# A four-stage block on eight groups of sequences: one ScalarE table for Exp and Ln, asked for only behind a Silu, with the order of the work made anew

## The chip, the cores and the metric

The kernel runs on one core of a Trainium2 chip. The metric is the device time of one execution in microseconds. Before the change three runs took 1175.41, 1177.56 and 1177.67 us, a median of 1177.56.

## What is computed

32 sequences of 128 tokens with 128 features pass through four layers. Cut to what matters:

```python
# cond: a mixture of 8 small experts (2 of them weighted per token) and a shared one
scores = softmax(logits); y = (leaky(x @ w_gate) * (x @ w_up)) @ w_down
# attn: layer norm, short convolution, selective scan over the tokens with 16 states a channel
u     = silu(conv(u) + conv_b)
delta = softplus(dt @ dt_proj_w + dt_proj_b)
A     = -exp(A_log)
h     = exp(delta * A) * h + delta * B * u          # one step per token
y     = sum(h * C) + u * D
x     = x + (mixed + (y * silu(res)) @ out_proj_w)
# cond2: attention on the new x, 16 heads, causal and key mask, bias, a null key
out   = layernorm((softmax(sim + bias) @ v) @ Wo)
# ffn: 15 experts, 3 weighted per token, and a shared one
x     = x + shared(out) + routed(out)
```

Softplus is computed as Ln(1 + Exp(.)), and 1/sqrt(var + eps) of the layer norms as Exp(-0.5 Ln(var + eps)). So ScalarE (ACT) needs Exp, Ln and Silu; its other work (copies, Prelu, Relu, Identity) asks for no load of its own.

## The kernel before

The sequences are worked in eight groups of four (512 tokens). A group goes through five stages: `mix` (router, five pairs of gate and up products, the sum `moe`, the first norm), `pre` (convolution products `u0`, `u1`, their Silus `su0`, `su1`, the gates `r0`, `r1`, the rows B and C `bc`, the step products `d`, the softplus `sp`, the product `du`), `scan` (16 states), `att` and `ffn`.

The order of the work is a text, `ORDER`: 1347 items `stage.item/group`, interleaving the stages of several groups. Each of the five engines walks this one list and issues, in its order, its own part of each item. So an engine that waits holds up whatever stands behind in the list for it, and a new list changes every engine's order at once. The list also fixes which of four PSUM banks (`work`) each product gets: the banks rotate over the uses in list order, and PE claims one only when the use four places earlier is released.

One state `s` of a group's scan: POOL makes `b{s}` (L657, `du` times a row of B that SP has loaded to all partitions), ACT makes the decays `a{s}` (two Exps, L814), DVE scans (`h{s}`, two halves, L1116), PE broadcasts the row of C (`c{s}`, L1354), DVE multiplies it in (`r{s}`, L1122) and POOL adds it up (L667). When the 16th state is read, DVE applies the gate (`att.end`, L1138).

The softplus of a group: PE's two products `d0`, `d1`; DVE adds the bias and clamps (L1092); ACT runs, for each half, Exp (L791) and Ln (L793), each waiting for the one before; DVE takes the maximum with the unclamped value, which it reads again from PSUM (L1097), and this releases the banks of `d0` and `d1`; then `du` (L1104), without which POOL's `b0` cannot start.

Tables on ACT: an instruction needs its function in the loaded table. `preload_act_table_set` asks for a table by name, here for the one with both Exp and Ln; it stands once at the program's start (L679) and behind each `r1` (L776). Where a function is missing from the table loaded at that point, a load of a table with it is put ahead of the instruction; for Exp and for Ln these are two different tables, neither of which holds the other. Such a load shows in the profile at the line of the instruction that needed it.

Other lines spoken of: L717 and L719 are Ln and Exp of a layer norm, L767 the Silus `su0` and `su1`, L774 the Silus `r0` and `r1`, L1189 DVE's step of the experts, which multiplies in their weights, L1273 the plain products on PE.

Of the kernel before, what the change touches and what calls it, by code (L numbers as in the profile page):

```python
# [59 lines left out]
class WorkBanks:  # L60
# [21 lines left out]
    scan.a12/0 scan.c11/0 scan.h12/0 pre.bc/1 scan.a13/0 scan.r11/0 pre.d/1 scan.c12/0 scan.b14/0 scan.r12/0
    scan.h13/0 scan.c13/0 scan.b15/0 scan.r13/0 scan.a14/0 scan.c14/0 scan.h14/0 scan.r14/0 scan.a15/0 scan.c15/0
    scan.h15/0 scan.r15/0 pre.sp/1 mix.m1/2 scan.c0/1 scan.a0/1 att.end/0 pre.du/1 mix.m2/2 scan.rows/1 att.op/0
    scan.skip/1 scan.b0/1 scan.b1/1 att.norm/0 scan.h0/1 pre.r1/1 scan.r0/1 scan.b2/1 mix.m3/2 att.xn2T/0 scan.a1/1
    att.q0/0 scan.b3/1 scan.c1/1 scan.h1/1 scan.r1/1 att.mask/0 att.q1/0 att.q2/0 att.q3/0 scan.a2/1 att.q4/0
# [10 lines left out]
    scan.r15/1 pre.r1/2 pre.du/2 mix.m2/3 mix.m3/3 att.end/1 att.mask/1 att.T3/0 scan.b0/2 scan.a0/2 scan.h0/2
    att.V3/0 scan.skip/2 att.op/1 scan.b1/2 att.norm/1 att.W3/0 scan.c0/2 scan.a1/2 att.xn2T/1 ffn.norm/0 scan.b2/2
    scan.r0/2 scan.h1/2 att.q0/1 att.q1/1 scan.b3/2 att.q2/1 ffn.xfT/0 att.q3/1 scan.a2/2 scan.c1/2 ffn.lgD/0 att.q4/1
    scan.h2/2 ffn.z15/0 ffn.router/0 scan.r1/2 scan.a3/2 att.q5/1 att.q6/1 att.q7/1 mix.m4/3 scan.h3/2 mix.xT/4  # L100
    att.k/1 att.v/1 att.S0/1 scan.c2/2 ffn.cwD/0 scan.r2/2 scan.a4/2 scan.b4/2 att.S1/1 ffn.acc-1/0 ffn.e0/0 scan.c3/2
    scan.b5/2 scan.r3/2 att.P0/1 scan.h4/2 mix.moe/3 scan.a5/2 scan.c4/2 ffn.e1/0 mix.xy/3 att.N0/1 scan.r4/2 ffn.e2/0
    ffn.e3/0 scan.h5/2 att.P1/1 ffn.e4/0 ffn.e5/0 scan.c5/2 mix.norm/3 att.T0/1 scan.a6/2 att.V0/1 scan.b6/2 att.N1/1
    scan.r5/2 scan.b7/2 scan.h6/2 att.S2/1 scan.c6/2 scan.a7/2 mix.xnT/3 scan.b8/2 att.T1/1 scan.r6/2 att.S3/1
    ffn.e6/0 att.P2/1 att.W0/1 scan.h7/2 scan.b9/2 scan.c7/2 ffn.e7/0 ffn.e8/0 scan.r7/2 ffn.e9/0 scan.b10/2 scan.c8/2
    scan.a8/2 att.P3/1 scan.h8/2 ffn.e10/0 scan.r8/2 mix.lgA/4 ffn.e11/0 mix.router/4 scan.a9/2 pre.u0/3 ffn.e12/0
# [5 lines left out]
    mix.m2/4 ffn.fin/0 scan.c0/3 mix.m3/4 att.end/2 pre.r0/3 scan.b0/3 att.V3/1 scan.b1/3 scan.h0/3 pre.r1/3 scan.b2/3
    att.op/2 scan.skip/3 att.norm/2 att.W3/1 mix.m4/4 att.xn2T/2 ffn.norm/1 scan.a1/3 att.q0/2 scan.r0/3 att.q1/2
    scan.h1/3 ffn.xfT/1 scan.a2/3 scan.b3/3 scan.h2/3 att.q2/2 att.q3/2 ffn.lgD/1 scan.a3/3 att.q4/2 att.q5/2 att.q6/2
    scan.h3/3 ffn.router/1 scan.c1/3 att.q7/2 att.mask/2 scan.r1/3 att.k/2 scan.a4/3 att.v/2 att.S0/2 ffn.z15/1
    scan.b4/3 ffn.cwD/1 scan.c2/3 scan.r2/3 att.S1/2 ffn.acc-1/1 scan.b5/3 att.P0/2 scan.c3/3 scan.r3/3 mix.moe/4
# [12 lines left out]
    ffn.xfT/2 att.q2/3 scan.a2/4 ffn.lgD/2 scan.b3/4 scan.h2/4 att.q3/3 att.mask/3 scan.c1/4 att.q4/3 ffn.router/2
# [147 lines left out]
def mixture_block_kernel(nc, A, out):  # L277
# [6 lines left out]
    with ExitStack() as ctx:  # L284
# [391 lines left out]
        @block.scalar  # L676
        def _(act):
            copy = ACT.Copy
            act.preload_act_table_set("natural_log_exp_and_others")  # L679
            flat = conv_t[:].rearrange("p k h m -> p (k h m)")  # L680

            copies = {
# [77 lines left out]
            def pre(item, g, out_of):  # L760
# [743 lines left out]
```

## Time and profile before

| | |
|---|---|
| median of three runs | 1177.56 us |
| profiled execution | 1176.46 us |
| its span, first to last instruction | 1174.3 us |
| PE matmul busy | 968.9 us (83%) |
| DVE busy | 924.6 us (79%) |
| ACT busy | 767.4 us (65%) |
| POOL busy | 736.6 us (63%) |
| mean granted TensorE clock | 0.919 of full speed |

An engine's busy time is the sum of its instructions' time. A wait is idle time of an engine, put down to the instruction whose end released it. The span is that of the instructions; the execution's own time is 2.2 us more. Lines are those of the kernel before.

### The profile page before, as it was taken

Reading aid. Unit: us, or ns where it says so; the run is one execution under the profiler, and the core shown is the slowest. Engines: PE = TensorE matmul, PEld = TensorE weight load, DVE = VectorE, ACT = ScalarE, POOL = GpSimd, SP = SyncE. Lnnn points to the kernel's source line nnn. Section 1 sums busy time; section 2 is a strip of 40 time slices with the busy share of each in tenths; the row PEclk is TensorE's granted clock in tenths of the full one; section 3 lists DMA queues with packets and bytes.
Section 4 is the critical chain, followed back from the end, with each engine's and each line's share of the span. In section 5 each row is a group of like instructions: output and inputs, shape, how many; then the busy total and the mean of one; then the engine's idle time right before and its main releaser. Section 6 shows DMA issues by size and latency. Waiting matters only on the chain. (4 is left out here: it accounts for less than half of the span.)

```text
span 1174.3 us, 17078 instructions
## 1 busy us (share of the span) xinstructions
PE 968.9 (83%) x5420; PEld 612.9 (52%) x5420; DVE 924.6 (79%) x1689; ACT 767.4 (65%) x1993; POOL 736.6 (63%) x318
## 2 busy tenths in 40 slices
PE   4874768668899879988998889979988888779988
PEld 2522225424566546654575457545664656546756
DVE  2548878788899799987898799978997788966424
ACT  1365467778677767776776877776777677546720
POOL 1138876788396766786486757975678758951300
PEclk9866758788999899998999999989999999989989
DMA  6221111011123113311122112311232112302113
GB/s 159 62 64 50 40 54 40 28 45 33 45 82 109 47 47 99 102 46 51 53 81 82 58 45 83 100 64 48 61 94 83 44 60 71 101 12 83 55 32 122
DMA packets 64127, 77.29 MB, mean 66 GB/s; under 512 B 13574, under 2 KB 31918, under 8 KB 64038
## 3 DMA queue, kind: packets, MB, share of 16 engines
q1 hardware_dynamic: 64038, 76.20, 21.5%
q8 instruction: 44, 0.72, 0.3%
q14 instruction: 45, 0.37, 0.1%
HBM read 73.58 MB, written 2.61 MB: 65 GB/s over the span
## 5 line engine op out<-in xcount | busy, mean ns | idle before, releaser
L667 POOL TENSOR_TENSOR y_sum<-y_sum,chain 128x1024 f32<-128x1024 f32 x128 | 303.4, 2370 | 197.3 <-DVE chain L1122 187.3
L657 POOL TENSOR_TENSOR chain<-du,b_wide 128x1024 f32<-128x1024 f32 x128 | 306.4, 2402 | 42.7 <-DVE du L1104 34.7
L1116 DVE TENSOR_TENSOR_SCAN chain<-decay,chain 128x512 f32<-128x512 f32 x256 | 297.6, 1205 | 20.1 <-ACT decay L814 10.3
L865 ACT ACTIVATE sc<-sc,neg_max 128x129 f32<-128x129 f32 x512 | 197.8, 389 | 15.2 <-DVE neg_max L1130 15.2
L814 ACT ACTIVATE decay<-delta,a_neg 128x508 f32<-128x508 f32 x256 | 169.1, 684 | 57.9 <-DVE chain L1116 57.5
L673 POOL TENSOR_TENSOR sc<-sc,den 128x2048 f32<-128x2048 f32 x32 | 116.3, 3638 | 94.3 <-DVE den L1167 94.3
L1433 PEld LDWEIGHTS ffn_sum<-f_w,fh 128*128 128x128 f32 x960 | 128.3, 198 | 83.4 <-DVE fh L1189 42.1
L1122 DVE TENSOR_TENSOR chain<-chain,c_wide 128x1024 f32<-128x1024 f32 x128 | 154.9, 1210 | 13.3 <-PE c_wide L1354 12.0
L1433 PE MATMUL ffn_sum<-f_w,fh 128*128 128x128 f32 x960 | 134.3, 285 | 14.8 <-DVE fh L1189 14.6
L1189 DVE SCALAR_TENSOR_TENSOR fh<-work,f_nb,cw_wide 128x512 f32<-128x512 f32 x120 | 88.0, 742 | 57.6 <-PE work L1273 44.8
L1273 PE MATMUL work<-xf_t,f_w 128*128 128x512 f32 x240 | 130.8, 629 | 0.5 <-DVE sc L1158 0.5
L1354 PE MATMUL c_wide<-bc,sel_bc 96*128 96x512 bf16 x128 | 54.5, 426 | 61.1 <-DVE chain L1122 61.0
L865 ACT ACTIVATION_READ_ACCUMULATOR sc<-sc,neg_max 128x1 f32 x512 | 96.2, 188 | 0.0
L1158 DVE TENSOR_TENSOR sc<-work,bias 128x512 f32<-128x512 f32 x128 | 84.7, 683 | 12.5 <-PE work L1399 12.3
L874 ACT ACTIVATE p_t<-work 128x512 f32<-128x512 f32 x128 | 67.8, 598 | 29.5 <-PE work L1410 29.4
L1130 DVE TENSOR_REDUCE neg_max<-sc 128x4 f32<-128x516 f32 x128 | 84.5, 681 | 0.0
L1427 PE MATMUL work<-w_o,o_t 128*128 128x128 f32 x512 | 71.8, 300 | 9.9 <-ACT o_t L882 5.9
L1410 PE MATMUL work<-ident,sc 128*128 128x128 f32 x512 | 68.7, 284 | 13.1 <-DVE sc L1158 4.6
L1427 PEld LDWEIGHTS work<-w_o,o_t 128*128 128x128 f32 x512 | 69.1, 214 | 19.5 <-ACT o_t L882 5.9
L1419 PE MATMUL work<-p_t,v_a 128*64 128x512 f32 x256 | 67.9, 648 | 6.4 <-DVE delta L1097 5.1
L1410 PEld LDWEIGHTS work<-ident,sc 128*128 128x128 f32 x512 | 59.2, 146 | 22.9 <-DVE sc L1158 7.2
L1273 PE MATMUL work<-x2n_t,w_q 128*128 128x512 f32 x128 | 64.6, 630 | 7.8 <-ACT x2n_t L825 6.7
(218 smaller groups left out, 1528.0 us busy)
## 6 DMA issues: line engine op xcount, KB each, us to landing
b_wide<-b_dram SPq DMA_DIRECT2D x128, 256.0 KB, 3.2
cw_wide<-cw_dram SPq DMA_DIRECT2D x120, 256.0 KB, 3.6
x_n<-in_x_dram SPq DMA_DIRECT2D x8, 256.0 KB, 3.9
out_dram<-x_n SPq DMA_DIRECT2D x8, 256.0 KB, 2.2
f_w<-in_L_ffn_eW_dram SPq DMA_DIRECT2D x2, 960.0 KB
bias<-in_fside_16xSxS_dram SPq DMA_DIRECT2D x4, 256.0 KB
w_q<-in_L_cond_Wq_dram SPq DMA_DIRECT2D x1, 512.0 KB
w_o<-in_L_cond_Wo_dram SPq DMA_DIRECT2D x1, 512.0 KB
```

Of the source, the lines that this page charges most:

```text
L657: pool.tensor_tensor(slot.rearrange("p (h t) -> p h t", h=2), du[:], b_wide[:, k % 4, :].unsqueeze(1).to_broadcast([P, 2, T]), ALU.mult).t ...
L667: pool.tensor_tensor(y_sum[:], y_sum[:], chain_slot(s, g), ALU.add).then_inc(*pool_scan.done(f"y{s}", g))
L673: pool.tensor_tensor(p, p, den[:, b % 2, :].unsqueeze(2).to_broadcast([P, NH, P]), ALU.mult).then_inc(*pool_att.done(f"pn_{b}", g))
L814: act.activation(decay[h][:].rearrange("p (b l) -> p b l", b=GB)[:, :, 1:], delta[:, g % 2, h, :].rearrange("p (b l) -> p b l", b=GB)[:, : ...
L865: ins = act.activation(sc[:, s, h, :], sc[:, s, h, :], ACT.Exp, bias=neg_max[:, s, h:h + 1], accum_out=den[:, s, h:h + 1])
L1116: dve.tensor_tensor_scan(half, decay[h][:], half, 0.0, ALU.mult, ALU.add).then_inc(*dve_scan.done(f"state{s}_{h}", g))
L1122: dve.tensor_tensor(halves, halves, c_wide[:].unsqueeze(1).to_broadcast([P, 2, T]), ALU.mult).then_inc(*dve_scan.done(f"read{s}", g))
L1189: dve.scalar_tensor_tensor(out=fh[:, e % 3, :], in0=out_of(f"z{e}")[:], scalar=f_nb1[:, e:e + 1], in1=cw_wide[:, e % 3, :], op0=ALU.max, o ...
L1273: return pe.matmul(o[:], lhsT, rhs, start=True, stop=True)
L1410: ins = pe.transpose(seq(o, j), sc[:, b % 2, 4 * i + j, 0:P], ident[:])
L1427: ins = pe.matmul(o[:, 0:P], o_t[:, k, :], w_o[:, k, :], start=(k == 0), stop=(k == 7))
L1433: ins = pe.matmul(seq(ffn_sum, b), seq(hidden, b), weights, start=False, stop=stop, skip_group_check=True)
```

## The change

The load at the program's start and the one behind `r1` are taken out. A flag remembers whether a Silu came since the last request; a helper `exp_and_ln` asks for the joint table when one did, or when nothing was asked for yet. It is called at the head of every item of ACT with an Exp or a Ln, ahead of the item's waits: the setup of `a_neg`, the norms, the two routers, the softplus, the decays and the attention's Exps. It is called nowhere else.

```diff
             copy = ACT.Copy
-            act.preload_act_table_set("natural_log_exp_and_others")
+            table = {"silu": None}
+
+            def exp_and_ln():
+
+                if table["silu"] is not False:
+                    act.preload_act_table_set("natural_log_exp_and_others")
+                table["silu"] = False
+
...
                 elif part == "scan":
+                    exp_and_ln()
                     act.activation(a_neg[:], a_neg[:], ACT.Exp).then_inc(*act_set.done("a_exp"))
...
             def normalise(stage, g):
...
+                exp_and_ln()
                 act.wait_ge(*dve.at(f"mv{GB - 1}", g))
...
                 elif item == "router":
+                    exp_and_ln()
                     act.wait_ge(*dve_mix.at("ls", g))
...
                     act.wait_ge(*pe_pre.at(f"u{h}", g))
+                    table["silu"] = True
                     act.activation(u_c[:, h, :], out_of(f"u{h}")[:], ACT.Silu,
...
                         act.wait_ge(*pe_att.at("op", g - 2))
+                    table["silu"] = True
                     act.activation(res_s[:, g % 2, h, :], out_of(f"r{h}")[:], ACT.Silu).then_inc(*act_pre.done(f"r{h}", g))
-                    if h == 1:
-                        act.preload_act_table_set("natural_log_exp_and_others")
...
                 elif item == "sp":
+                    exp_and_ln()
                     for h in range(2):
...
                     s = int(item[1:])
+                    exp_and_ln()
                     if s == 0:
...
                     s = b % 2
+                    exp_and_ln()
                     act.wait_ge(*dve_att.at(f"mx3_{b}", g))
...
                 elif item == "router":
+                    exp_and_ln()
                     act.wait_ge(*dve_ffn.at("ls", g))
```

`ORDER` is replaced by another list of the same 1347 items; 1178 places hold another item than before. Three stretches of both lists, broken into lines anew, each ending with a group's first scan:

```diff
--- before.py
+++ after.py
 ORDER = """
 ...
-    scan.r15/0 pre.sp/1 mix.m1/2 scan.c0/1 scan.a0/1 att.end/0 pre.du/1 mix.m2/2 scan.rows/1 att.op/0
-    scan.skip/1 scan.b0/1 scan.b1/1 att.norm/0 scan.h0/1
+    scan.r15/0 pre.sp/1 pre.r1/1 scan.c0/1 scan.a0/1 att.end/0 pre.du/1 mix.m2/2 att.op/0 scan.skip/1 att.norm/0
+    scan.rows/1 scan.b0/1 scan.b1/1 scan.h0/1
 ...
-    pre.bc/4 scan.r10/3 att.W0/2 att.V1/2 scan.a12/3 ffn.e14/1 scan.c11/3 att.T2/2 scan.h12/3 scan.a13/3
-    scan.rows/4 scan.b13/3 scan.r11/3 pre.d/4 scan.c12/3 scan.r12/3 pre.sp/4 scan.h13/3 scan.b14/3 scan.b15/3
-    att.W1/2 mix.cwA/5 mix.m0/5 att.V2/2 scan.c13/3 scan.a14/3 pre.r0/4 att.W2/2 scan.r13/3 scan.c14/3
-    scan.h14/3 pre.r1/4 scan.r14/3 pre.du/4 ffn.acc14/1 scan.a15/3 scan.h15/3 scan.b0/4 mix.m1/5 scan.c15/3
-    scan.a0/4 scan.b1/4 mix.m2/5 scan.r15/3 mix.m3/5 scan.c0/4 att.T3/2 scan.skip/4 ffn.fin/1 att.end/3
-    scan.h0/4
+    pre.bc/4 scan.c12/3 scan.b14/3 scan.r12/3 pre.r1/4 scan.a13/3 ffn.e14/1 scan.c13/3 att.V1/2 scan.b15/3
+    scan.h13/3 scan.r13/3 scan.a14/3 ffn.acc14/1 scan.c14/3 scan.h14/3 scan.a15/3 scan.h15/3 scan.r14/3 att.T2/2
+    pre.d/4 scan.c15/3 scan.r15/3 pre.sp/4 att.W1/2 pre.du/4 scan.rows/4 att.end/3 ffn.fin/1 scan.b0/4 att.V2/2
+    scan.a0/4 att.N3/2 scan.c0/4 mix.m1/5 att.W2/2 scan.skip/4 scan.h0/4
 ...
-    pre.bc/7 scan.c11/6 scan.b12/6 att.W0/5 scan.b13/6 scan.a12/6 pre.d/7 scan.r11/6 pre.sp/7 ffn.e12/4 att.V1/5
-    att.W1/5 scan.c12/6 att.N3/5 scan.h12/6 scan.a13/6 scan.b14/6 scan.r12/6 scan.h13/6 scan.a14/6 ffn.e13/4
-    scan.c13/6 scan.h14/6 scan.b15/6 att.T2/5 scan.r13/6 ffn.e14/4 scan.a15/6 scan.c14/6 ffn.acc14/4 scan.r14/6
-    att.V2/5 scan.a0/7 scan.h15/6 scan.c15/6 scan.r15/6 att.T3/5 scan.rows/7 pre.r0/7 ffn.fin/4 pre.r1/7
-    att.end/6 pre.du/7 att.op/6 att.W2/5 att.norm/6 att.V3/5 att.W3/5 scan.b0/7 scan.b1/7 att.xn2T/6 att.q0/6
-    scan.c0/7 scan.h0/7
+    pre.bc/7 scan.a14/6 att.W1/5 scan.c14/6 att.N3/5 att.V2/5 scan.h14/6 scan.a15/6 ffn.e12/4 scan.r14/6
+    att.W2/5 scan.h15/6 pre.d/7 scan.c15/6 scan.r15/6 ffn.e13/4 scan.c0/7 pre.sp/7 ffn.e14/4 att.T3/5 att.mask/6
+    pre.du/7 ffn.acc14/4 scan.rows/7 att.end/6 ffn.fin/4 scan.a0/7 scan.b0/7 scan.skip/7 scan.b1/7 scan.h0/7
 ...
```

## Rows read from the trace of the kernel before

**Rows 1.** Windows of the steady middle and the end (columns first).
```profile
core 0: us, PE busy (x) PEld busy (x) DVE busy (x) ACT busy (x) POOL busy (x), PEclk, DMA share, GB/s
300.00:900.00 600.00, 533.23 (x3147) 343.30 (x3147) 531.92 (x956) 438.78 (x1182) 427.58 (x173) 0.97 0.23 69
...
1044.00:1174.00 130.00, 117.01 (x748) 82.30 (x748) 57.35 (x153) 54.30 (x191) 14.36 (x4) 0.96 0.21 67
```

**Rows 2.** Line L1138: durations (ns) of its instructions, first and last start.
```profile
L1138 DVE TENSOR_TENSOR res_s<-res_s,y_sum x8: 1212/1226/2881, 166.9 to 1043.5; 128x1024 f32<-128x1024 f32 x8
```

**Rows 3.** Groups by line, ACT: count, busy us, mean ns, idle before.
```profile
L814 ACT ACT_TABLE_LOAD x18 | 23.1, 1283 | 0.3
L793 ACT ACT_TABLE_LOAD x16 | 20.5, 1283 | 0.3
...
L791 ACT ACT_TABLE_LOAD x9 | 11.5, 1283 | 0.2
...
L776 ACT ACT_TABLE_LOAD x8 | 10.3, 1283 | 0.1
...
L717 ACT ACT_TABLE_LOAD x2 | 2.6, 1283 | 0.0
L719 ACT ACT_TABLE_LOAD x2 | 2.6, 1283 | 0.0
```

**Rows 4.** Timeline of ACT, group 4's softplus (start, us, engine, line).
```profile
522.49 0.63 ACT L791 ACTIVATE delta<-delta 128x512 f32<-128x512 f32 x1 [0.55 <-DVE delta L1092]
523.14 1.28 ACT L793 ACT_TABLE_LOAD   x1
524.43 0.63 ACT L793 ACTIVATE delta<-delta 128x512 f32<-128x512 f32 x1
```

**Rows 5.** Timeline of DVE there; in brackets idle before and releaser.
```profile
525.10 0.75 DVE L1097 SCALAR_TENSOR_TENSOR delta<-work,cols,delta 128x512 f32<-128x512 f32 x1 [0.86 <-ACT delta L793]
528.98 0.75 DVE L1097 SCALAR_TENSOR_TENSOR delta<-work,cols,delta 128x512 f32<-128x512 f32 x1 [3.13 <-ACT delta L793]
```

**Rows 6.** Timeline of PE there.
```profile
529.79 2.08 PE L1273 MATMUL work<-x_t,w_up 128*128 128x512 f32 x2 [2.76 <-DVE delta L1097]
```

**Rows 7.** Line L1097: what DVE waited for, then who waited for it.
```profile
  ACT delta L793: 27.8, 13
...
  PE work L1273: 11.4, 5
...
  PE work L1419: 5.1, 2
  PE work L1299: 4.5, 3
```

**Rows 8.** Waits of DVE: us in total, times, longest us.
```profile
DVE fh L1189 <- PE work L1273: 44.8, 43, 10.5
...
DVE chain L1116 <- ACT decay L814: 10.3, 10, 2.1
...
DVE xn_n L1000 <- ACT rstd_att L719: 7.3, 8, 1.9
```

**Rows 9.** The page: a group (busy, mean ns), a DMA issue (landing).
```profile
L657 POOL TENSOR_TENSOR chain<-du,b_wide 128x1024 f32<-128x1024 f32 x128 | 306.4, 2402 | 42.7 <-DVE du L1104 34.7
...
b_wide<-b_dram SPq DMA_DIRECT2D x128, 256.0 KB, 3.2
```

**Rows 10.** Timeline of DVE, last read to next scan, groups 0 and 2.
```profile
161.78 1.22 DVE L1122 TENSOR_TENSOR chain<-chain,c_wide 128x1024 f32<-128x1024 f32 x1
...
168.06 1.22 DVE L1104 TENSOR_TENSOR du<-delta,u_c 128x1024 f32<-128x1024 f32 x1
...
177.58 2.33 DVE L1116 TENSOR_TENSOR_SCAN chain<-decay,chain 128x512 f32<-128x512 f32 x2
...
417.67 1.22 DVE L1122 TENSOR_TENSOR chain<-chain,c_wide 128x1024 f32<-128x1024 f32 x1
...
424.72 2.33 DVE L1116 TENSOR_TENSOR_SCAN chain<-decay,chain 128x512 f32<-128x512 f32 x2
```

More of the change, by code:

```diff
@@ L82 @@
[L82 to L86, printed above, removed]
@@ L97 @@
[L97 to L101, printed above, removed]
@@ L102 @@
[L102 to L106, printed above, removed]
@@ L112 @@
[L112 to L116, printed above, removed]
@@ L127 @@
-    scan.b1/4 mix.m2/5 scan.r15/3 mix.m3/5 scan.c0/4 att.T3/2 scan.skip/4 ffn.fin/1 att.end/3 scan.h0/4 att.op/3
-    att.V3/2 att.norm/3 att.W3/2 att.xn2T/3 ffn.norm/2 scan.b2/4 att.q0/3 scan.r0/4 scan.a1/4 scan.h1/4 att.q1/3
-    ffn.xfT/2 att.q2/3 scan.a2/4 ffn.lgD/2 scan.b3/4 scan.h2/4 att.q3/3 att.mask/3 scan.c1/4 att.q4/3 ffn.router/2
-    att.q5/3 scan.r1/4 att.q6/3 scan.a3/4 ffn.z15/2 att.q7/3 ffn.cwD/2 att.k/3 scan.b4/4 att.v/3 scan.h3/4 scan.c2/4
-    scan.r2/4 att.S0/3 mix.m4/5 scan.c3/4 ffn.e0/2 scan.r3/4 scan.a4/4 ffn.acc-1/2 att.S1/3 scan.h4/4 scan.b5/4
@@ L182 @@
-    scan.c11/7 scan.r11/7 scan.a12/7 ffn.e12/5 ffn.e13/5 scan.c12/7 att.W1/6 scan.h12/7 scan.a13/7 scan.b14/7
-    scan.r12/7 scan.h13/7 att.T2/6 scan.a14/7 scan.b15/7 scan.c13/7 scan.r13/7 scan.h14/7 scan.c14/7 scan.r14/7
-    att.V2/6 scan.c15/7 scan.a15/7 scan.h15/7 att.W2/6 scan.r15/7 ffn.e14/5 ffn.acc14/5 ffn.fin/5 att.end/7 att.T3/6
-    att.op/7 att.V3/6 att.norm/7 att.W3/6 att.xn2T/7 att.q0/7 att.q1/7 ffn.norm/6 att.q2/7 att.q3/7 att.q4/7 ffn.xfT/6
-    att.q5/7 ffn.lgD/6 ffn.router/6 att.q6/7 att.mask/7 att.q7/7 att.k/7 att.v/7 att.S0/7 ffn.z15/6 ffn.cwD/6 att.S1/7
@@ L192 @@
-    ffn.e11/7 ffn.e12/7 ffn.e13/7 ffn.e14/7 ffn.acc14/7 ffn.fin/7
+    set.mix mix.xT/0 mix.lgA/0 mix.router/0 mix.cwA/0 mix.m0/0 mix.m1/0 mix.m2/0 mix.m3/0 mix.m4/0 mix.moe/0 mix.xy/0
+    set.scan mix.norm/0 mix.xT/1 mix.xnT/0 mix.lgA/1 pre.u0/0 mix.router/1 pre.su0/0 pre.u1/0 pre.su1/0 set.last
+    scan.skip/0 pre.bc/0 pre.d/0 scan.rows/0 pre.sp/0 mix.cwA/1 pre.du/0 mix.m0/1 mix.m1/1 scan.a0/0 scan.b0/0
+    scan.b1/0 scan.c0/0 scan.b2/0 scan.h0/0 scan.a1/0 scan.r0/0 scan.b3/0 scan.h1/0 mix.m2/1 pre.r0/0 scan.c1/0
@@ new lines @@
+    scan.b15/1 scan.r13/1 pre.sp/2 scan.h14/1 att.W1/0 pre.r1/2 mix.m3/3 scan.rows/2 scan.a15/1 scan.c14/1 att.T2/0
+    scan.r14/1 scan.h15/1 mix.m4/3 scan.c15/1 scan.r15/1 att.end/1 att.V2/0 att.T3/0 pre.du/2 scan.b0/2 att.W2/0
+    scan.a0/2 att.op/1 att.V3/0 att.norm/1 att.W3/0 att.xn2T/1 ffn.norm/0 mix.xT/4 scan.c0/2 att.q0/1 ffn.xfT/0
+    scan.h0/2 ffn.lgD/0 scan.b1/2 scan.skip/2 ffn.router/0 scan.r0/2 scan.a1/2 scan.h1/2 att.q1/1 scan.b2/2 att.q2/1
+    att.q3/1 att.mask/1 att.q4/1 att.q5/1 scan.a2/2 scan.c1/2 mix.lgA/4 scan.b3/2 att.q6/1 scan.r1/2 att.q7/1 att.k/1
@@ new lines @@
+    scan.r13/2 scan.a14/2 pre.sp/3 scan.h14/2 att.V2/1 att.T3/1 scan.a15/2 scan.c14/2 att.W2/1 scan.r14/2 scan.c15/2
+    scan.h15/2 scan.r15/2 mix.m0/4 scan.a0/3 mix.m1/4 pre.du/3 att.end/2 pre.r0/3 scan.b0/3 mix.m2/4 mix.m3/4
+    scan.h0/3 scan.b1/3 pre.r1/3 scan.a1/3 att.op/2 att.V3/1 att.norm/2 scan.b2/3 mix.m4/4 att.W3/1 att.xn2T/2
+    ffn.norm/1 scan.c0/3 scan.skip/3 scan.r0/3 att.q0/2 att.q1/2 att.q2/2 ffn.xfT/1 mix.xT/5 scan.h1/3 att.q3/2
+    ffn.lgD/1 ffn.router/1 att.q4/2 scan.c1/3 scan.r1/3 att.q5/2 scan.b3/3 att.mask/2 att.q6/2 scan.a2/3 att.q7/2
@@ new lines @@
+    scan.a14/3 ffn.acc14/1 scan.c14/3 scan.h14/3 scan.a15/3 scan.h15/3 scan.r14/3 att.T2/2 pre.d/4 scan.c15/3
+    scan.r15/3 pre.sp/4 att.W1/2 pre.du/4 scan.rows/4 att.end/3 ffn.fin/1 scan.b0/4 att.V2/2 scan.a0/4 att.N3/2
+    scan.c0/4 mix.m1/5 att.W2/2 scan.skip/4 scan.h0/4 mix.m2/5 att.op/3 scan.b1/4 att.T3/2 att.norm/3 att.V3/2
+    scan.a1/4 scan.r0/4 att.xn2T/3 scan.b2/4 att.W3/2 att.q0/3 att.q1/3 scan.h1/4 scan.c1/4 ffn.norm/2 scan.r1/4
+    scan.a2/4 att.q2/3 mix.m3/5 scan.b3/4 att.q3/3 scan.h2/4 scan.c2/4 ffn.xfT/2 mix.m4/5 scan.a3/4 ffn.lgD/2
@@ new lines @@
+    ffn.e14/2 scan.c13/4 scan.b15/4 scan.a14/4 scan.r13/4 scan.h14/4 mix.m0/6 scan.a15/4 pre.r0/5 scan.c14/4
+    ffn.acc14/2 pre.r1/5 scan.r14/4 scan.rows/5 att.T3/3 scan.h15/4 scan.c15/4 scan.r15/4 mix.m1/6 ffn.fin/2 pre.du/5
+    scan.a0/5 att.W2/3 scan.b0/5 att.end/4 mix.m2/6 mix.m3/6 scan.h0/5 att.op/4 scan.b1/5 scan.b2/5 scan.a1/5
+    scan.c0/5 att.V3/3 att.norm/4 att.W3/3 att.xn2T/4 ffn.norm/3 scan.skip/5 att.q0/4 scan.r0/5 scan.h1/5 mix.m4/6
+    ffn.xfT/3 att.q1/4 ffn.lgD/3 scan.a2/5 scan.h2/5 att.q2/4 att.q3/4 ffn.router/3 mix.xT/7 att.q4/4 att.q5/4
@@ new lines @@
+    att.N3/4 pre.bc/6 att.V1/4 pre.d/6 scan.r13/5 pre.sp/6 scan.a14/5 ffn.e14/3 att.W1/4 scan.c14/5 scan.h14/5
+    att.T2/4 scan.a15/5 scan.r14/5 att.V2/4 scan.c15/5 ffn.acc14/3 scan.h15/5 att.T3/4 scan.c0/6 att.W2/4 scan.a0/6
+    scan.rows/6 scan.r15/5 scan.skip/6 ffn.fin/3 att.end/5 pre.du/6 att.op/5 att.mask/5 att.V3/4 att.norm/5 att.W3/4
+    att.xn2T/5 ffn.norm/4 pre.r0/6 scan.b0/6 att.q0/5 att.q1/5 scan.b1/6 scan.h0/6 scan.r0/6 att.q2/5 mix.m2/7
+    scan.a1/6 scan.h1/6 att.q3/5 mix.m3/7 scan.c1/6 ffn.xfT/4 scan.a2/6 ffn.lgD/4 ffn.router/4 att.q4/5 att.q5/5
@@ new lines @@
+    scan.h14/6 scan.a15/6 ffn.e12/4 scan.r14/6 att.W2/5 scan.h15/6 pre.d/7 scan.c15/6 scan.r15/6 ffn.e13/4 scan.c0/7
+    pre.sp/7 ffn.e14/4 att.T3/5 att.mask/6 pre.du/7 ffn.acc14/4 scan.rows/7 att.end/6 ffn.fin/4 scan.a0/7 scan.b0/7
+    scan.skip/7 scan.b1/7 scan.h0/7 att.V3/5 scan.a1/7 att.op/6 att.norm/6 scan.b2/7 scan.r0/7 scan.b3/7 att.W3/5
+    scan.h1/7 att.xn2T/6 scan.a2/7 scan.c1/7 att.q0/6 ffn.norm/5 att.q1/6 att.q2/6 scan.r1/7 ffn.xfT/5 att.q3/6
+    scan.h2/7 att.q4/6 ffn.lgD/5 ffn.router/5 scan.a3/7 att.q5/6 att.q6/6 att.q7/6 scan.c2/7 scan.r2/7 pre.r0/7
@@ L193 @@
+    ffn.norm/7 ffn.e14/6 ffn.xfT/7 ffn.lgD/7 ffn.acc14/6 ffn.router/7 ffn.z15/7 ffn.cwD/7 ffn.fin/6 ffn.acc-1/7
+    ffn.e0/7 ffn.e1/7 ffn.e2/7 ffn.e3/7 ffn.e4/7 ffn.e5/7 ffn.e6/7 ffn.e7/7 ffn.e8/7 ffn.e9/7 ffn.e10/7 ffn.e11/7
+    ffn.e12/7 ffn.e13/7 ffn.e14/7 ffn.acc14/7 ffn.fin/7
 """
```

175 lines of the change are left out of this document (85 added, 90 removed).

## The prediction

> **What bounds the kernel now.** I began with the stages. In the 600 us from 300 to 900, where the eight groups overlap fully, PE is busy 533.2 us and DVE 531.9, so each stands still for about 67 us (11%); ACT has 438.8 and POOL 427.6 [rows 1]. Two engines are equally near their limit, each fed by the other, with the granted clock at 0.97, which is the 2.4 GHz level nearly throughout. The last 130 us are another regime: the gating of the last group (L1138) starts at 1043.5 [rows 2], and from 1044 on PE is busy 117.0 of 130 while ACT has 54.3 [rows 1]. No table load stands there in either list, so I give that tail nothing.
>
> Second, by line and shape, the table loads, 1283 ns each [rows 3]: 16 ahead of the Ln of the softplus (L793), 9 ahead of its Exp (L791), 18 ahead of a decay (L814), 8 asked for by hand behind the second Silu (L776), 2 and 2 in the layer norms (L717, L719). They are ACT's, and ACT is not full, so their sum says nothing yet; what matters is who stands behind one.
>
> Third, that. For group 4 the softplus starts on ACT at 522.49, and what waits for its end starts at 528.98: Exp 0.63, load 1.28, Ln 0.63, load, Exp, load, Ln [rows 4, 5]. DVE's max of the second half (L1097) waits 3.13 us for it, that of the first 0.86 [rows 5]. PE waits too, 2.76 us behind the second [rows 6], since L1097 frees the PSUM banks of d0 and d1, which PE's next products claim. Over the run DVE stands 27.8 us before L1097, in 13 waits, and PE's matmuls stand 11.4 + 5.1 + 4.5 = 21.0 us behind it [rows 7]. So both near-full engines are stopped by the same thing, eight times: a stop that their overlap cannot hide.
>
> **The change, part by part.** *Softplus.* With the one table that holds both functions, L793's 16 loads go and L791's 9 become 1, group 0's, asked for ahead of the wait. Per group three loads leave the path, 3 x 1.28 = 3.85 us: one ahead of the first half's end, two more ahead of the second's. What is then late? Exp and Ln of the second half take 1.26 us, against which DVE has the 0.75 us of the first half's max [rows 4, 5]: a rest of at most 0.51 us, 8 x 0.51 = 4.1 us. DVE gains up to 27.8 - 4.1 = 23.7; PE gains between 21.0 - 4.1 = 16.9 and 21.0 [rows 7]. I take 19 us, PE's middle, since PE is the engine that ends the run.
>
> *Norms.* Four loads go. Those ahead of Ln fall where ACT waits for the statistics anyway; those ahead of Exp stand between Ln and DVE, which waits 7.3 us for it in 8 norms of the att stage [rows 8]. Two such loads are 2.6 us: I take 2, ends 0 and 2.6.
>
> *Decays and Silus.* From the printed list, with a table kept until a function is missing from it, I count 19 loads ahead of a decay instead of 18, one more at L774, none more or fewer at L767. All 18 cost DVE 10.3 us of waiting now [rows 8]. I take 0; ends plus and minus 10.3. The 8 loads of L776 are not saved as time: each moves to the next Exp or Ln, nearly always one of those decays, so that the copies between no longer stand behind it. Before, eight decays paid a load coming out of the softplus instead; those are the ones that make room.
>
> *New loads.* One ahead of the first router's Exp, and one at the first Copy, where the one at the program's start was. Both stand while ACT waits for the first inputs; uncovered they cost 1.28 us each. All in all 16 + 8 + 8 + 4 = 36 go and 3 come (L814, L774, the router; the one at the start only changes its place): 33 x 1.283 = 42.3 us less on ACT. That is not the saving, because most of it lies where ACT would have waited.
>
> *The list.* All five engines walk it, so every engine's order changes, PSUM bank rotation included. The instructions stay the same. SP's row loads of the scan move with the item scan.rows: four b_wide loads a group, 3.2 us from issue to landing [rows 9]; in groups 4 and 7 they now come behind the softplus instead of well ahead. There they have du (1.2 us) and the end of the group before as cover; uncovered, 3.2 us in each. Around the softplus the two lists differ in one thing that matters: before, only group 1's stands behind the last read of the group before (r15); in the new list group 4's and 7's do too. Such an order took 161.78 + 1.22 = 163.0 to 177.58, 14.6 us, from the read to the next scan, where the early softplus of group 3 left 417.67 + 1.22 = 418.89 to 424.72, 5.8 us [rows 10]. But that 14.6 held softplus and norm loads that go. Without them the chain is two maxes (1.5 [rows 5]), du (1.2 [rows 10]) and POOL's first product (2.4 [rows 9]): 5.1 us, about the 5.8 of the early order. I take 0, with ends of plus and minus 8.8 (= 14.6 - 5.8), the nearest pair of rows for what one arrangement of a boundary can cost against another.
>
> **The sum.** 19 + 2 + 0 + 0 + 0 = 21 us. The profiled execution took 1176.46 us (its span 1174.3 and 2.2 around it), 1.1 below the median of the three runs: 1176.5 - 21 = 1155.5, **1155 us**. What can be told from no change here is about 0.2%, 2.4 us.
>
> What a switch costs beside its load shows in the softplus: a load starts at 523.14 and the next Ln at 524.43, 1.29 later [rows 4], which leaves no time for anything but the load. The Trainium skill (ScalarE: Activation LUTs, What ACT_TABLE_LOAD costs) adds a drain of about 1380 ns to each load, about 2.66 us together; by that, as an estimate, each softplus would lose 8.0 us and the kernel could come out up to 33 us (8 x 4.1) lower still. The trace disagrees, so the sum goes by the trace.
>
> **Rivals.** *A. More than the waits.* Stops spread: after the softplus of group 4 PE's c_wide and DVE's read came late as well. If the whole of DVE's 27.8 and 2.6 comes out and the list adds one 8.8: 1176.5 - 39.2 = 1137. For it: both engines stop together. Against: neither can go faster than its 533 of 600.
>
> *B. Half of it returns as other waits.* The largest wait on DVE is the experts' line L1189 for PE, 44.8 us [rows 8]; it is untouched, and freed DVE time may only lengthen it. Half of 21: 1166.
>
> *C. No change*, because each load comes back. The loads that nobody asks for are put in somewhere; they might be put in again ahead of each Exp and Ln, whatever is asked for. Then 1176, plus or minus 2. Against it: with 24 norms in the program only 2 loads stand at L717 and 2 at L719 [rows 3], so the table asked for at L776 is kept through the norms until a Silu comes. The Trainium skill (ScalarE: Activation LUTs, Table sets: the hidden batching unit) says that the compiler puts a load before every activation that needs one; those rows agree, since an Exp under the joint table needs none.
>
> *D. Slower: the boundaries into groups 4 and 7.* If there the softplus, du, the rows and POOL's first product follow the last read one behind another and nothing covers them, each costs up to 8.8 us and 3.2 for the rows, 24 us for both; with only half of the 21 coming through, 1176.5 + 24 - 10.5 = 1190. It decides only once the two boundaries together lose more than the waits give back: 10.5 us each at the full gain, 5.3 at half. For it: the one boundary of this kind in the trace is the longest of the two shown. Against: the loads in it go, and the list puts att.end, ffn.fin and products of the next mixture in between.
>
> **How the numbers follow.** Forecast near 1155: 0.52. A: 0.08. B: 0.15. C or a balance of gains and losses: 0.07. D: 0.18. Faster by over 0.2%: 0.52 + 0.08 + 0.15 = 0.75; within: 0.07; slower: 0.18. The forecast's own range is 21 plus or minus about 12 (8.8 for a boundary, the decays' 10.3 not both at once, 2.1 for PE's middle): 1143 to 1168. The range for 8 in 10 takes in A's end and C, and leaves out most of D: **1136 to 1181**.
>
> **What would show it.** Right: no load at L793 or behind the first Exp of a softplus, ACT's busy time near 767.4 - 42.3 = 725 us; a softplus of some 2.6 us; the wait of L1097 under 5 us in total instead of 27.8, and PE's behind it under 5; busy PE and DVE unchanged but in a shorter span; the tail from the last gating still about 130 us. B would show L1097's wait gone and L1189's grown by as much. D would show more than 12 us from r15 to the next scan into groups 4 and 7. What would make the forecast wrong is a list that stops PE or DVE elsewhere: then the largest waits have new names and the periods between gatings are uneven.

## The result and the profile after

The changed kernel took 1121.88 us, the median of four runs (1117.57 to 1124.14), against 1177.12 for the kernel before, timed with it: a ratio of 0.9529, 95% interval 0.9496 to 0.9561. That is 55 us, 2.6 times the 21 forecast, and below the range of 1136 to 1181. In what follows differences are taken from such ratios: 0.01 is 11.8 us.

The page of the kernel after, its span and its first part:

```profile
span 1115.4 us, 17045 instructions
PE 952.0 (85%) x5420; PEld 606.5 (54%) x5420; DVE 914.6 (82%) x1689; ACT 724.3 (65%) x1960; POOL 734.7 (66%) x318
```

ACT lost 43.1 us, as counted (42.3). But PE's busy time fell too, by 16.9 us, and DVE's by 10.0, with the same instructions. The groups by line, of the kernel after, show 42 table loads where the list had been counted to 42; L685 is the request in the helper, L787 the gates' Silu, L779 that of u, L707 the first Copy (they answer to [rows 3]):

```profile
L685 ACT ACT_TABLE_LOAD x21 | 26.9, 1283 | 0.4
L787 ACT ACT_TABLE_LOAD x11 | 14.1, 1283 | 0.2
L779 ACT ACT_TABLE_LOAD x9 | 11.5, 1283 | 0.2
L707 ACT ACT_TABLE_LOAD x1 | 1.3, 1283 | 4.2 <-POOL ones L638 4.2
```

The softplus of group 4 in the timeline of ACT, after, beside [rows 4]: four instructions with nothing between them, 2.47 us from 511.94 to 514.41 instead of 6.46.

```profile
511.94 0.63 ACT L803 ACTIVATE delta<-delta 128x512 f32<-128x512 f32 x1 [1.33 <-DVE delta L1107]
512.60 0.63 ACT L805 ACTIVATE delta<-delta 128x512 f32<-128x512 f32 x1
513.14 0.61 ACT L803 ACTIVATE delta<-delta 128x512 f32<-128x512 f32 x1
513.78 0.63 ACT L805 ACTIVATE delta<-delta 128x512 f32<-128x512 f32 x1
```

What DVE waited for at its maximum (L1112; L1097 in the kernel before) in the query by line: 0.7 us in one wait, against 27.8 in 13 [rows 7].

```profile
  ACT delta L805: 0.7, 1
```

The windows of the middle and of the last 130 us, after (columns as in [rows 1]): in 600 us PE now does 544.5 and DVE 556.2 us of work, at a granted clock of 0.99 instead of 0.97. The tail, from the start of the last gating to the end, is about as long as before: 128 us (987.6 to 1115.4) against 131.

```profile
300.00:900.00 600.00, 544.52 (x3289) 353.00 (x3288) 556.16 (x978) 433.46 (x1198) 464.30 (x188) 0.99 0.25 74
985.00:1115.00 130.00, 114.72 (x739) 81.93 (x737) 57.41 (x153) 53.23 (x188) 16.90 (x6) 0.96 0.23 68
```

And the boundaries into groups 4 and 7, of which rival D was made, in the timeline of DVE after: from the end of the last read (L1137) to the next scan (L1131) 7.0 us (513.69 to 520.68) and 8.6 us (875.53 to 884.08), beside 14.6 and 5.8 in [rows 10].

```profile
512.48 1.21 DVE L1137 TENSOR_TENSOR chain<-chain,c_wide 128x1024 f32<-128x1024 f32 x1
...
520.68 2.34 DVE L1131 TENSOR_TENSOR_SCAN chain<-decay,chain 128x512 f32<-128x512 f32 x2 [0.24 <-POOL chain L658]
...
874.33 1.20 DVE L1137 TENSOR_TENSOR chain<-chain,c_wide 128x1024 f32<-128x1024 f32 x1
...
884.08 2.34 DVE L1131 TENSOR_TENSOR_SCAN chain<-decay,chain 128x512 f32<-128x512 f32 x2 [1.67 <-POOL chain L658]
```

So most of the signs that the prediction named came out (not that busy PE and DVE stay unchanged), and the time did not. Two things were changed at once, the requests and the list; the first experiments take them apart.

### The profile page after: what moved, and what is told of

Its sections match the earlier page's. It is cut to its first block and busy times, and to the rows that moved or that the text cites. A ratio compares the mean times of both kernels' runs of the same rounds, so it can differ in the third digit from the quotient of the medians.

```text
span 1115.4 us, 17045 instructions
## 1 busy us (share of the span) xinstructions
PE 952.0 (85%) x5420; PEld 606.5 (54%) x5420; DVE 914.6 (82%) x1689; ACT 724.3 (65%) x1960; POOL 734.7 (66%) x318
## 5 line engine op out<-in xcount | busy, mean ns | idle before, releaser
L1131 DVE TENSOR_TENSOR_SCAN chain<-decay,chain 128x512 f32<-128x512 f32 x256 | 297.4, 1203 | 16.6 <-POOL chain L658 13.0
L1448 PEld LDWEIGHTS ffn_sum<-f_w,fh 128*128 128x128 f32 x960 | 127.2, 196 | 73.7 <-issue 43.1
L1137 DVE TENSOR_TENSOR chain<-chain,c_wide 128x1024 f32<-128x1024 f32 x128 | 154.8, 1209 | 6.3 <-PE c_wide L1369 4.5
L1288 PE MATMUL work<-xf_t,f_w 128*128 128x512 f32 x240 | 127.9, 617 | 5.8 <-DVE sc L1173 3.6
L1204 DVE SCALAR_TENSOR_TENSOR fh<-work,f_nb,cw_wide 128x512 f32<-128x512 f32 x120 | 87.9, 738 | 52.1 <-PE work L1288 49.6
L1369 PE MATMUL c_wide<-bc,sel_bc 96*128 96x512 bf16 x128 | 52.0, 406 | 50.2 <-DVE chain L1137 49.9
L1414 PEld LDWEIGHTS work<-k_t,q_t 64*128 64x128 f32 x1024 | 69.2, 191 | 1.6
L1442 PE MATMUL work<-w_o,o_t 128*128 128x128 f32 x512 | 64.6, 280 | 6.3 <-ACT o_t L896 4.4
L1414 PE MATMUL work<-k_t,q_t 64*128 64x128 f32 x1024 | 69.0, 274 | 0.0
L1442 PEld LDWEIGHTS work<-w_o,o_t 128*128 128x128 f32 x512 | 61.4, 195 | 12.9 <-ACT o_t L896 5.7
```

The costliest lines, as they stand in the source:

```text
L1131: dve.tensor_tensor_scan(half, decay[h][:], half, 0.0, ALU.mult, ALU.add).then_inc(*dve_scan.done(f"state{s}_{h}", g))
L1137: dve.tensor_tensor(halves, halves, c_wide[:].unsqueeze(1).to_broadcast([P, 2, T]), ALU.mult).then_inc(*dve_scan.done(f"read{s}", g))
L1288: return pe.matmul(o[:], lhsT, rhs, start=True, stop=True)
L1414: last.append(pe.matmul(o[:, j * P:(j + 1) * P], q_t[r:r + 64, head_at(4 * quad + j) // 2, tok], k_t[r:r + 64, tok], start=False, stop=(j ...
L1442: ins = pe.matmul(o[:, 0:P], o_t[:, k, :], w_o[:, k, :], start=(k == 0), stop=(k == 7))
L1448: ins = pe.matmul(seq(ffn_sum, b), seq(hidden, b), weights, start=False, stop=stop, skip_group_check=True)
```

## Requests or list: four kernels

**The old list with the new requests.** The whole of the changed kernel, with `ORDER` as it was.

> The new table requests with the list of before (40 loads by count instead of 75). Theory T (what the change gained are the loads themselves, and their stops spread further than the waits that show): 1121 to 1130 us, most of the 55 us. Theory L (the loads are worth the forecast 21 us, the rest is the new list as a list): 1150 to 1160 us. Theory X (a list and its loads fit each other; a list is good only with the loads it was made for): 1165 us or more. In all three the wait of DVE for the softplus falls from 27.8 us to under 5.

Measured: 1143.08 us, ratio 0.9719 (0.9691 to 0.9747), with 40 loads. The requests alone are worth 33 us; that lies between what T and L expected.

**The new list with the old requests.** The kernel before with the new `ORDER`.

> The new list with the table requests of before (75 loads by count). T: back near 1177 us, since all 33 loads are back. L: 1138 to 1148 us (the list keeps its 34 us, the loads cost about 21). X: worse than before, over 1185 us.

Measured: 1162.30 us, ratio 0.9880 (0.9856 to 0.9903), with 75 loads. The list alone is worth 14 us. Together the two would give 47; they gave 55, so 8 us come only from both.

**The new list with the softplus' loads put back.**

```diff
                 for h in range(2):
                     act.wait_ge(*dve_pre.at(f"cl{h}", g))
+                    if h:
+                        act.preload_act_table_set("exp_and_others")
                     act.activation(..., ACT.Exp)
+                    act.preload_act_table_set("natural_log")
                     act.wait_ge(*act_pre.at(f"e{h}", g))
                     act.activation(..., ACT.Ln, bias=1.0)
+                table["silu"] = True
```

> The changed kernel with two single tables asked for inside the softplus again (three loads between its four instructions, the joint table asked for behind it), nothing else. If the softplus alone carries the loads' worth: as slow as the new list with all old requests, within 5 us, and DVE's wait for the softplus back at 20 us or more. If the loads elsewhere (norms, decays, behind r1) matter as much: about half of that difference.

Measured: 1151.73 us, ratio 0.9806 (0.9757 to 0.9855), with 72 loads; DVE waits 29.3 us for the softplus again. The loads in and right behind it are worth 0.0277, 33 us; what else the old requests make (eight loads in the norms among it) 0.0074, 9 us. That is neither all nor half, the two expectations, but about four fifths. Span and first part of its page, for below:

```profile
span 1148.8 us, 17075 instructions
PE 962.3 (84%) x5420; PEld 612.3 (53%) x5420; DVE 913.2 (79%) x1689; ACT 763.9 (66%) x1990; POOL 734.7 (64%) x318
```

**The old list with one request in the softplus.** The kernel before, one line more:

```diff
                 elif item == "sp":
+                    act.preload_act_table_set("natural_log_exp_and_others")
                     for h in range(2):
```

> The kernel of before with one request of the joint table at the head of the softplus, everything else as before, the request behind r1 too. If the path through the softplus is the loads' whole worth: within 4 us of the old list with all new requests. T: 1125 to 1135 us; L: 1153 to 1162 us; X: 1165 us or more.

Measured: 1140.97 us, ratio 0.9690 (0.9651 to 0.9728). One line does what all the requests do on that list, though it leaves 48 loads and not 40. Of the 27 loads that go, 17 stood in the softplus, eight ahead of decays and two in the norms, so it comes nearest to the term that the prediction had priced for the softplus, and its rows are worth reading closely. Span and first part of its page:

```profile
span 1137.5 us, 17051 instructions
PE 950.1 (84%) x5420; PEld 604.0 (53%) x5420; DVE 926.0 (81%) x1689; ACT 732.1 (64%) x1966; POOL 736.7 (65%) x318
```

And DVE's wait at its maximum in the query by line (L794 is the softplus' Ln; us, times):

```profile
  ACT delta L794: 4.1, 8
```

The rest of that wait is 4.1 us, to the tenth what the prediction left over (8 x 0.51); that is in part luck, since the longest of the eight is 1.2 us and not at most 0.51.

The span is 36.8 us shorter, and the time divides in two ways. By PE, idle time, span less busy time, fell from 1174.3 - 968.9 = 205.4 to 1137.5 - 950.1 = 187.4, by 18.0 us, near the 19 of the forecast; the other 18.8 are PE's busy time, for which the sum had no term. By DVE, whose busy time hardly differs (924.6 and 926.0), it is idle time alone, 249.7 and 211.5: 38.2 us less. Three of DVE's waits make 33.6 of that: the one for the softplus (27.8 to 4.1), the one of the scans for a decay (10.3 [rows 8] to 5.0), and the one of the reads for the row of C (12.0 to 7.4), which stands among DVE's waits before as

```profile
DVE chain L1122 <- PE c_wide L1354: 12.0, 7, 3.3
```

and with the one request, followed by that of the scans, as

```profile
DVE chain L1123 <- PE c_wide L1355: 7.4, 7, 2.1
DVE chain L1117 <- ACT decay L815: 5.0, 8, 1.3
```

Waits of both these kinds stand right behind group 4's softplus in the kernel before (timeline of DVE; the softplus ends at 528.95):

```profile
536.67 1.22 DVE L1122 TENSOR_TENSOR chain<-chain,c_wide 128x1024 f32<-128x1024 f32 x1 [3.29 <-PE c_wide L1354]
538.87 2.34 DVE L1116 TENSOR_TENSOR_SCAN chain<-decay,chain 128x512 f32<-128x512 f32 x2 [0.98 <-ACT decay L814]
```

The loads put back on the new list (the experiment ahead of this one) make the span 33.4 us longer: by DVE 34.8 us of idle time, 28.6 of it the wait for the softplus; by PE 23.1 of idle and 10.3 of busy time. So the account by DVE's idle time holds on both lists, while PE's two halves do not come again.

Where PE's busy time can come from shows in windows of 10 us around group 4's softplus, first in the kernel before (522.49 to 528.95 is the softplus), the granted clock being the third number from the end:

```profile
515.00:525.00 10.00, 8.96 (x56) 6.10 (x52) 9.17 (x9) 8.38 (x15) 8.05 (x4) 1.00 0.22 66
525.00:535.00 10.00, 6.34 (x14) 1.69 (x14) 5.12 (x6) 5.62 (x9) 7.05 (x4) 0.73 0.19 63
535.00:545.00 10.00, 9.41 (x43) 5.03 (x39) 6.87 (x6) 8.89 (x13) 4.74 (x2) 0.93 0.00 0
```

then in the old list with the one request, whose softplus runs from 504.43 to 506.90:

```profile
495.00:505.00 10.00, 8.64 (x52) 5.87 (x48) 9.30 (x10) 8.35 (x14) 8.05 (x4) 1.00 0.22 56
505.00:515.00 10.00, 8.91 (x43) 4.37 (x43) 8.90 (x11) 7.62 (x14) 9.92 (x5) 1.00 0.18 63
515.00:525.00 10.00, 8.67 (x35) 4.00 (x34) 9.40 (x11) 6.25 (x11) 9.31 (x5) 1.00 0.15 41
```

Before, PE and DVE stand together, PE gets 14 matmuls done in 10 us, and the clock of that stretch and the next is 0.73 and 0.93, which is partly its 1.2 GHz level; with the loads gone it stays at 2.4 GHz in the windows shown. Over the run the mean granted clock goes from 0.919 to 0.938.

But group 4's softplus is the clearest of the eight. In the kernel with the one request the clock falls as well behind group 3's, to 0.73 from 389 to 399 us, and from 300 to 900 us it is 0.97 in both kernels. Nor does the clock carry half of the gain. Four other runs of the kernel before had a mean granted clock of 0.930 to 0.932 and spans of 1170.7 to 1171.5 us; two runs of the kernel with the one request had 0.931 and spans of 1140.2 and 1141.5. At the same mean clock some 30 us remain, so that, as an estimate from these runs, about 6 of the 36 go with the clock. No kernel here held the clock, and none took away one of DVE's three waits alone.

## What the remaining loads and their number cost

Two kernels keep every activation instruction but leave out the Silu's function, and with it the loads, one per list:

```diff
-                    act.activation(u_c[:, h, :], ..., ACT.Silu, bias=conv_b[:, h:h + 1])
+                    act.activation(u_c[:, h, :], ..., ACT.Relu, bias=conv_b[:, h:h + 1])
-                    act.activation(res_s[:, g % 2, h, :], ..., ACT.Silu)
+                    act.activation(res_s[:, g % 2, h, :], ..., ACT.Prelu, alpha=LEAK)
```

> The old list with the new table requests, and Silu replaced by Relu (u) and Prelu (r): the activations stay, but no function ever leaves the joint table, so that of some 40 loads 2 are left. It leaves out the Silu's function. If the remaining loads of the Silus cost their place too (each beside a decay): 1115 to 1130 us against 1143 with them. If they lie in idle time of ACT: 1138 to 1145 us.

> The new list with the same replacement; it leaves out the Silu's function. Theory P (the new list is better because it places the loads that are left where they cost nothing): 1115 to 1125 us, and the gap to the old list without loads shrinks from 21 us to under 6. Theory Q (the list is better as a list, loads or none): the gap stays at 15 us or more.

Measured: 1133.05 us on the old list, ratio 0.9641 (0.9604 to 0.9678), and 1121.14 on the new one, 0.9538 (0.9514 to 0.9561). On the old list the 38 loads of the Silus still cost 9 us; on the new list the 40 cost nothing that can be measured. The gap between the lists shrinks from 22 us (0.9719 to 0.9529) to 12 (0.9641 to 0.9538). That is neither P's gap (under 6) nor Q's (15 or more) but between them: the new list puts the loads that are left where they cost nothing that shows, and it is better by 12 us without any.

**As many loads off the path.** One load behind each of the 32 copies of the attention's output:

```diff
                     act.activation(a_n[:, b, :], out_of(f"wo_{b}")[:, 0:P], copy)...
+                    act.preload_act_table_set("natural_log_exp_and_others")
+                    table["silu"] = False
```

> The changed kernel with one more load of the joint table behind each of the 32 copies of the attention's output (a_n), about as many loads as the softplus had with what followed it. If the number of loads on ACT counts: about 1150 us, as with the loads in the softplus. If only their place counts: under 1130 us.

Measured: 1128.27 us, ratio 0.9607 (0.9577 to 0.9638). The groups by line of this kernel (L904 is the added request):

```profile
L904 ACT ACT_TABLE_LOAD x32 | 41.1, 1283 | 0.6
```

And the first part of its page:

```profile
PE 955.2 (85%) x5420; PEld 607.6 (54%) x5420; DVE 913.6 (81%) x1689; ACT 765.4 (68%) x1992; POOL 734.6 (65%) x318
```

With 41.1 us more on ACT the kernel is 9 us slower. The kernel with the softplus' loads had 30 loads more than the changed kernel, 38.5 us, and was 33 us slower. Per load that is 1.1 us in and behind the softplus, and 0.3 us behind the attention's copies.

**Fewer loads, by moving items.** The items `pre.r0/g` and `pre.r1/g` of each group set right behind `pre.su1/g`, 20 loads instead of 42.

> The changed kernel with the items r0 and r1 of each group moved to right behind su1, so that a group's four Silus stand together: 20 loads by count instead of 42. If the loads of r cost their place: 1105 to 1118 us. If they lie in idle time, or the move puts PE's two products in the way of the rows that the softplus waits for: 1120 to 1130 us.

Measured: 1132.93 us, ratio 0.9640 (0.9600 to 0.9679), 13 us slower with 22 loads fewer, and slower than either expectation. Among DVE's waits, that of the scan for the decay is 11.6 us, where the changed kernel has 3.5 (second line):

```profile
DVE chain L1133 <- ACT decay L829: 11.6, 7, 3.4
```

```profile
DVE chain L1131 <- ACT decay L827: 3.5, 5, 1.1
```

Fewer loads alone are worth nothing that shows on this list (0.9538 with two), so the 13 us are the price of the shifted items. Which shift did it, the Silus on ACT or the two products on PE, was not told apart.

## Where the list gains and where it loses

The new list's first scan starts at 80.4 us, that of the old list with the same requests at 77.3. Among PE's waits after, and in the timeline of SP's queue after, stands why: SP asks for the second group's x only at 37.05, behind all the weights, and PE waits for it.

```profile
PE work L1279 <- DMA x_n<-in_x_dram: 6.3, 1, 6.3
```

```profile
36.45 0.56 SPq L560 DMA_DIRECT2D w_o<-in_L_cond_Wo_dram  x1
37.05 6.10 SPq L581 DMA_DIRECT2D x_n<-in_x_dram  x1
```

**The second x earlier**, one item moved in the new list:

```diff
-    ... mix.m4/0 mix.moe/0 mix.xy/0 set.scan mix.norm/0 mix.xT/1 mix.xnT/0 ...
+    ... mix.m4/0 mix.xT/1 mix.moe/0 mix.xy/0 set.scan mix.norm/0 mix.xnT/0 ...
```

> The changed kernel with one item moved: mix.xT/1 back to ahead of set.scan, where the old list has it, so that SP asks for the second group's x ahead of the weights' 40 loads and not behind them. In the changed kernel PE stands 6.3 us for that x at 47.8 us. If the first stretch is on the path: 1114 to 1118 us, and the first scan starts at 74 to 76 us instead of 80.4. If the scan of group 0 takes it back: 1120 to 1124 us.

Measured: 1115.43 us, ratio 0.9496 (0.9470 to 0.9523). The first scan now starts at 75.9 us, the first of the two starts in the query by line, and the wait for x is gone from PE's list.

```profile
L1133 DVE TENSOR_TENSOR_SCAN chain<-decay,chain x256: 1147/1198/1225, 75.9 to 975.6; 128x512 f32<-128x512 f32 x128
```

**The old list's head, the new list's tail**: the old list up to `pre.du/0`, then the other items in the new order.

> The old list up to du of group 0, then all other items in the new list's order, new table requests. If the new list's start costs what the traces show (first scan 3.1 us later than in the old list with the same requests, last read of group 0 6.1 us later): 1115 to 1119 us. If the later order needs its own start: 1122 us or more.

Measured: 1113.89 us, ratio 0.9484 (0.9462 to 0.9506), by its median the fastest kernel of the study. Neither of the two was timed beside the changed kernel; by the ratios they are 4 and 5 us faster, with intervals that overlap its own, while in their traces, one of each, every scan starts earlier, by 4.5 to 6.3 us and by 6.3 to 8.6 us. So the late x is shown as a wait, and its price in time is not clear of the noise.

**Both lists, one behind the other**, with the cut at the last read of group 2, `scan.r15/2`, in either order.

> The old list up to the last read of group 2, then the rest in the new list's order, new table requests. If the list's gain is made stretch by stretch: at the cut the old list is 4.3 us behind the new one, so 1124 to 1129 us. If it hangs on the whole list: nearer to the old list's 1143.

> The new list up to the last read of group 2, then the rest in the old list's order, new table requests. Stretch by stretch: 1136 to 1141 us, only 4.3 us better than the old list throughout. On the whole list: over 1143.

Measured: old then new 1126.66 us, ratio 0.9598 (0.9571 to 0.9625); new then old 1142.58, ratio 0.9720 (0.9693 to 0.9746), the second a little above its 1141. With the old list in front the new one still makes 14 of its 22 us behind the cut; with the new list in front none is left. If the gain were made stretch by stretch alone, the two would add up to 22; they make 14, and the 8 missing stand against an uncertainty of some 7. So most of the gain is made behind the cut, and whether a part of it needs the whole list is at the edge of what these runs tell.

What makes the 12 us without loads? The pages of the two kernels without Silu, old list first:

```profile
span 1126.8 us, 17005 instructions
PE 947.3 (84%) x5420; PEld 602.3 (53%) x5420; DVE 923.8 (82%) x1689; ACT 671.9 (60%) x1920; POOL 736.7 (65%) x318
```

```profile
span 1118.5 us, 17005 instructions
PE 957.2 (86%) x5420; PEld 609.0 (54%) x5420; DVE 912.3 (82%) x1689; ACT 673.9 (60%) x1920; POOL 734.6 (66%) x318
```

DVE's idle time is nearly equal, 203.0 and 206.2 us; its busy time is 11.5 us shorter. It is the same instructions, some of them held up; 4.7 of the 11.5 us are the router's subtraction (last section). PE's busy time, at a mean clock of 0.942 and 0.931, is 9.9 us longer in the faster kernel. Whether 11 us of DVE are worth 12 of the kernel, two more runs asked.

**DVE work that nobody waits for**, three reductions in six groups, in one kernel behind the router's subtraction, in the other behind the last addition of a group:

```diff
+                for i in range(3):
+                    dve.tensor_reduce(extra[:, 4 * i:4 * i + 4], bias[:, 4 * i:4 * i + 4, :], AX.X, ALU.max, negate=True)
```

> The changed kernel with three more reductions of DVE (0.68 us each, on a constant, into a tile that nobody reads) in the router of mix, behind the subtraction of the maximum, in groups 2 to 7: 6 x 3 x 0.68 = 12.2 us of DVE. If DVE's time is worth its length at the end: 1131 to 1137 us. If DVE's 200 us of idle time take it in: 1120 to 1125 us.

> The same three reductions behind the last addition of a group (fin) in groups 0 to 5, again 12.2 us of DVE. As above: 1131 to 1137 us if DVE's time is worth its length wherever it falls in the overlap, 1120 to 1125 us if it is taken in here, and then the place decides.

Measured: in the router 1130.70 us, ratio 0.9616 (0.9584 to 0.9648), 10 us slower; at the group's end 1122.11, ratio 0.9555 (0.9519 to 0.9592), 3 us, within the intervals no change. Both added 11 us of DVE, by line 18 reductions of 675 and 672 ns:

```profile
L1031 DVE TENSOR_REDUCE extra<-bias 128x4 f32<-128x512 f32 x18 | 11.2, 675 | 0.0
```

```profile
L1214 DVE TENSOR_REDUCE extra<-bias 128x4 f32<-128x512 f32 x18 | 11.1, 672 | 0.0
```

So 11 us more of DVE cost nearly their length in one place, and nothing that is clear in the other. The shorter busy time can carry the 12 us; how much of them it does carry is left open.

## Why the prediction was wrong

The sign, the count of loads, ACT's busy time, the length of the softplus, the wait that goes and its rest, the nearly unchanged tail and the shape of the boundaries were right. Rival C (each load comes back) is refuted by 42 loads instead of 75, rival D by boundaries of 7.0 and 8.6 us. Rival B is refuted too: DVE's wait for the experts' products, 44.8 us [rows 8], is 49.6 after, 4.8 more, not half of 21. Most of that wait lies in the last 130 us in both kernels; ahead of the last gating it is 8.8 us before and 6.3 after, so there the 27.8 for the softplus was DVE's largest. Rival A, more than the waits, had the direction and the late c_wide and read, and at 1137 was still 15 us short.

Two steps of the sum failed.

*"I take 19 us, PE's middle, since PE is the engine that ends the run."* The softplus, with the decays behind it, is worth 36 us on the old list (0.0310, one line changed). The term took only PE's waits straight behind the softplus' maximum. DVE, as near its limit as PE, stood still 38.2 us less: the 23.7 that the prediction had priced and set aside, 4.6 in late reads, and 5.3 in the waits for decays, for which the sum had 0. Eight loads ahead of decays left the path with those inside the softplus, and the load that followed `r1` cost nothing that shows at its new place (the old list with one request in the softplus and with all of them differ by 3 us, the intervals overlap). PE's idle time did fall by 18.0, but its busy time fell by 18.8 as well. The clock, which the prediction noted as 0.97 "nearly throughout" and left out of the sum, can have a part in that; at equal mean clock 30 us of the 36 remain, so it is not half of the price. That the three waits of DVE are what the time went by is read from one profile of each kernel, on both lists; they were not taken apart.

*"The list: I take 0, with ends of plus and minus 8.8."* It was worth 22 us with the new requests, 14 with the old ones, and the bound was taken from one boundary between two groups, while the list changes every wait of every engine. About 10 of the 22 are the Silus' loads, which the new list hides and the old one does not; some 4 may have gone the other way at the second x (6.3 us of PE's wait, intervals that overlap), where SP's queue should have been followed past `set.scan`, and was not. What makes the other 12 is open in part: DVE's shorter busy time can carry them.

The term for the norms, 2 us, is too small to be told here: on the old list all the other requests together add nothing to the softplus' one, which itself takes two of the norms' four loads along; on the new list with the old requests the loads outside the softplus cost 9.

## What to carry to other kernels

Where two engines are equally near their limit, price a stop on both and not on the one with the smaller waits, and add what stands still right behind it: here the waits of DVE came to 33.6 us of a gain of 36.8, where PE's said 19. Before a lower clock is made the cause, compare runs of both kernels with the same mean clock. A load costs by its place: about 1.1 us a load in and behind the softplus, 0.3 behind the attention's copies, for the same 1.28 us of ACT. Where a whole order is replaced, bound its effect by swapping lists in experiments, not by one boundary; and read the queues at the start, where PE waited 6.3 us for one transfer issued behind the weights.

## What was not expected of the hardware

In and behind group 4's stop of PE at the softplus the granted clock was 0.73 and 0.93, in windows that stood at 1.00 without it, and PE's busy time over the profiled run, at a mean clock of 0.919 against 0.938, was 18.8 us longer for the same 5420 matmuls. PE's busy time did not rank the kernels, though: of the two without Silu the faster one had 957.2 us, the slower 947.3.

A DVE instruction on two SBUF operands stood still until POOL's had ended. In the kernel before, the router's subtraction on 128x32 elements, which takes 0.19 us at its shortest, started at 369.03 and took 1.65, to 370.68; POOL's addition ran from 368.28 to 370.63 (timelines of DVE and of POOL):

```profile
369.03 1.65 DVE L1011 TENSOR_TENSOR lg_mix<-lg_mix,mx_mix 128x32 f32<-128x32 f32 x1
```

```profile
368.28 2.35 POOL L667 TENSOR_TENSOR y_sum<-y_sum,chain 128x1024 f32<-128x1024 f32 x1 [0.24 <-DVE chain L1122]
```

Its mean over the eight groups is 770 ns before and 311 after, and 899 against 307 in the two kernels without Silu: in this line the new list has less of it. The Trainium skill (SBUF — State Buffer, Reading the diagram) calls the ports shared by the two engines an exclusive lock, held for the whole instruction of whichever comes first, against a DVE instruction with two SBUF inputs where POOL's reads SBUF too; the row agrees, the end of POOL's instruction being the end of the hold.
